# A vision transformer on eight cores: the first two image pairs embedded straight from their pixels, and new orders on every engine

**Trace summary.** The page is one execution under the profiler, slowest core; times in us unless marked ns, Lnnn a source line. Parts: engine busy times, 40 slices in busy tenths (PEclk is TensorE's granted clock), DMA queues, the critical chain, the costliest instruction groups (busy, mean ns, idle before and its releaser), DMA issues.

```text
span 247.0 us, 5574 instructions; the slowest of 8 cores (240.0 to 247.0 us)
## 1 busy us (share of the span) xinstructions
PE 227.8 (92%) x2152; PEld 172.6 (70%) x2152; DVE 154.0 (62%) x412; ACT 130.8 (53%) x249; POOL 100.6 (41%) x99
## 2 busy tenths in 40 slices
PE   7923988989999999999999999999999999989994
PEld 5813865965875976977688587859777676777563
DVE  4530486284486587498667877778588697751081
ACT  2310071065165357766756746864696968855411
POOL 0000150573764358950957197425227205342040
PEclk9975996797999999999999999999999999985599
DMA  6999957995977801599031532200000020000021
GB/s 92 143 140 135 133 82 164 113 140 114 165 133 92 156 23 44 104 138 156 17 103 49 78 92 62 67 3 0 3 0 3 3 65 4 1 3 0 3 65 33
DMA packets 16988, 18.04 MB, mean 73 GB/s; under 512 B 1676, under 2 KB 14464, under 8 KB 16962
## 3 DMA queue, kind: packets, MB, share of 16 engines
q1 hardware_dynamic: 16626, 16.76, 40.1%
q10 hardware_dynamic: 336, 0.93, 2.5%
HBM read 8.62 MB, written 1.61 MB: 41 GB/s over the span
## 4 chain that ended last, share of the span: by engine, by line
PE 80%; DMA 8%; ACT 4%; SPq 2%; DVE 2%; issue 1%; ACTq 1%
PE bank L710 17%; PE bank L824 11%; PE bank L806 9%; DMA x_pack<-x_stage 6%; PE bank L778 5%; PE bank L752 5%; PE bank L808 5%; PE bank L741 5%; PE bank L857 3%; PE bank L837 3%; PE bank L875 3%; PE bank L763 3%; PE bank L865 3%; PE bank L726 3%; DMA pixels<-in_x 2%; PE bank L845 2%
## 5 line engine op out<-in xcount | busy, mean ns | idle before, releaser
L414 ACT ACTIVATE probs<-bank 100x396 f32<-100x396 f32 (+1 forms) x128 | 59.7, 499 | 43.3 <-PE bank L808 42.5
L562 DVE TENSOR_REDUCE row_max<-bank 100x2 fp32r<-100x394 f32 (+1 forms) x128 | 68.4, 561 | 17.9 <-PE bank L778 17.2
L710 PE MATMUL bank<-wtok_sb,x_pack 126*100 126x128 f32 (+1 forms) x320 | 43.2, 293 | 10.1 <-DMA x_pack<-x_stage 9.9
L306 POOL TENSOR_TENSOR rstd<-var,neg_half 100x4 f32<-100x4 f32 (+1 forms) x18 | 17.1, 949 | 80.9 <-DVE var L520 80.9
L710 PEld LDWEIGHTS bank<-wtok_sb,x_pack 126*100 126x100 f32 (+1 forms) x320 | 39.6, 181 | 13.7 <-issue 10.5
L806 PE MATMUL bank<-q_hl,k_hi 32*97 32x198 f32 (+1 forms) x256 | 45.3, 297 | 2.0 <-ACT probs L414 2.0
L201 POOL COPY x_stage<-pixels 84x980 f32<-84x980 f32 (+1 forms) x19 | 33.2, 1757 | 23.9 <-DMA pixels<-in_x 15.8
L778 PE MATMUL bank<-k_hi,q_hl 32*98 32x198 f32 (+1 forms) x256 | 41.6, 286 | 0.7 <-ACT k_hi L395 0.4
L806 PEld LDWEIGHTS bank<-q_hl,k_hi 32*97 32x97 f32 (+1 forms) x256 | 30.4, 163 | 15.1 <-issue 7.6
L808 PE MATMUL bank<-q_max,k_lo 32*97 32x198 f32 (+1 forms) x256 | 39.3, 255 | 0.0
L808 PEld LDWEIGHTS bank<-q_max,k_lo 32*97 32x97 f32 (+1 forms) x256 | 30.8, 166 | 0.0
(11 more groups left out here) (63 smaller groups left out, 320.8 us busy)
## 6 DMA issues: line engine op xcount, KB each, us to landing
pixels<-in_x SPq DMA_DIRECT2D x48, 150.1 KB
x_pack<-x_stage SPq DMA_DIRECT2D x28, 162.4 KB
x_pack<-x_stage SPq DMA_DIRECT2D x14, 129.9 KB
out<-out_sb SPq DMA_DIRECT2D x7, 100.0 KB
out<-out_sb SPq DMA_DIRECT2D x7, 96.0 KB
x_pack<-x_stage ACTq DMA_DIRECT2D x4, 162.4 KB
qkv_sb<-in_qkv_weights SPq DMA_DIRECT2D x1, 320.0 KB, 12.2
wtok_sb<-in_wtok SPq DMA_DIRECT2D x1, 315.0 KB
```

The lines of the kernel that those rows point to most:

```text
L306: nc.gpsimd.tensor_tensor(rstd[i][:, at], var[i][:, at], neg_half[:, at], ALU.pow)\
L414: nc.scalar.activation(probs[m][0:KEYS[kt], kt, j, :], ST[u % 2][0:KEYS[kt], 0:G * W], ACT.Exp, scale=DK ** -0.5).then_inc(exp_ready, 1)
L562: nc.vector.reduce_max(row_max[m][0:rows, qt, 32 * j + DK:32 * j + DK + G], SA[u % 2][0:rows, 0:G * W].rearrange("p (g t) -> p g t", g=G)[ ...
L710: last = mm(psum[0:rows, c:c + D], x_pack[n % 2][0:k, m, t, t0:t0 + rows], wtok_sb[0:k, t, :], start=t == 0, stop=t == STEPS - 1)
```

**Old kernel.**

| | before |
|---|---|
| measured, median of 3 | 248.9 us (247.43 to 249.04) |
| profiled execution, its own time | 248.82 us |
| span of its slowest core (core 1) | 247.0 us |
| spans of the eight cores | 240.0 to 247.0 us |
| mean granted TensorE clock by core | 0.931 (core 1) to 0.972 (cores 0 and 6) |
| PE busy, core 1 | 227.8 us (92%) |
| VectorE, ScalarE, GpSimd busy, core 1 | 154.0, 130.8, 100.6 us |
| DMA from HBM and within the core | 18.04 MB |

**Task.**

```python
patches = img.reshape(Bn, C, N_P, P, N_P, P).transpose(0, 2, 4, 1, 3, 5).reshape(Bn, N_P * N_P, IN_DIM)
tokens = einsum('bsd,hd->bsh', patches, W) + b          # IN_DIM = 3 * 14 * 14 = 588
h = concatenate([cls, tokens], axis=1) + pos            # 197 tokens
n = layernorm(h)
Q, K, V = einsum(n, q_proj) + q_bias, einsum(n, k_proj) + k_bias, einsum(n, v_proj) + v_bias
P = softmax(einsum('bhqk,bhmk->bhqm', Q, K) / D_K ** 0.5)
h = h + einsum('bhqm,bhmk->bhqk', P, V).reshape(b, n, d) @ out_w.T
h = h + (gelu(layernorm(h) @ tril(W1).T + b1) @ tril(W2).T + b2)
```

**Change tried.** Pairs 0 and 1 are no longer packed or hopped. Their embedding reads the pixel tiles directly: 14 matmuls of 42 rows per quarter, one for each pixel column of the patch, where five of up to 126 rows stood; the stationary operand is read with a stride of 14 elements. A second layout of the embedding weights (`wtok_first`, 42 x 14 x 128) is loaded for them into the memory of `x_pack[1]`. The pixel tiles get a margin of zeros at each end, and a third tile (`pixels_beside`) takes the second image of pairs 0 and 1. Loads of pixel tiles now wait for the embeddings of the pairs that used them. The lists of calls of all five engines are new from end to end; of them the starts and, for TensorE, the end are shown.

```diff
-def vit_kernel(nc, x, wtok, token_consts, place_consts, qkv_weights, ffn_weights, b2_rows, out):
+def vit_kernel(nc, x, wtok, wtok_first, token_consts, place_consts, qkv_weights, ffn_weights, b2_rows, out):
     ctx = ExitStack()
...
-        pixels = [sb(f"pixels{p}", [HIGH + ROWS, GRID * IMG]) for p in range(2)]
-        x_stage = sb("x_stage", [HIGH + ROWS, SHIFTS, STEPS, W])
+        pixels = [sb(f"pixels{p}", [2 * ROWS, W * PATCH]) for p in range(2)]
+        pixels_beside = sb("pixels_beside", [ROWS, W * PATCH])
+        x_stage = sb("x_stage", [2 * ROWS, SHIFTS, STEPS, W])
         x_pack = [sb(f"x_pack{p}", [SHIFTS * ROWS, 2, STEPS, W]) for p in range(2)]
+        wtok_first_sb = x_pack[1][0:ROWS, :, :, :].rearrange("p m t w -> p (m t w)")[:, 0:PATCH * D]\
+            .rearrange("p (q d) -> p q d", d=D)
...
+        def pixels_of(n, m):
+
+            return pixels_beside if n < 2 and m == 1 else pixels[n % 2]
+
         def rows_of(n, m):
 
-            first = (HIGH if n == 0 else ROWS) * (m or 0)
-            return slice(first, first + (2 * ROWS if m is None else ROWS))
-
-        def pack_part(copy, n, s, m=None):
-
-            r = rows_of(n, m)
-            return copy(x_stage[r, s, 0:steps(s), 1:SEQ],
-                        pixels[n % 2][r, :].rearrange("p (g q) -> p q g", q=PATCH)[:, s::SHIFTS, :])
-
-        def hop_part(queue, n, s, m):
-
-            return queue.dma_start(x_pack[n % 2][ROWS * s:ROWS * (s + 1), m, 0:steps(s), :],
-                                   x_stage[rows_of(n, m), s, 0:steps(s), :])
...
 
-                arrived = pixels_in[n % 2][m]
-                if n == 2:
-                    for s in range(SHIFTS):
-                        sp.wait_ge(first_packed[m][s], 1)
-                elif n == 3:
-                    for s in range(SHIFTS):
-                        sp.wait_ge(second_packed[s], 1)
-                elif n > 3:
-                    sp.wait_ge(packed, SHIFTS * (n - 3))
+                if n < 2:
+                    arrived = early_in[n][m]
+                    if n == 1 and m == 1:
+                        sp.wait_ge(tok_done, 2)
+                else:
+                    arrived = pixels_in[n % 2][m]
+                    if n < 4 and m == 0:
+                        sp.wait_ge(tok_done, (1, 3)[n % 2])
+                    upto(sp, packed, SHIFTS * (n - 3))
                 for c in range(C):
                     at = rows_of(n, m).start + PATCH * c
                     sp.dma_start(
-                        pixels[n % 2][at:at + PATCH, :].rearrange("p (i w) -> p i w", w=IMG),
+                        pixels_of(n, m)[at:at + PATCH, PATCH:SEQ * PATCH].rearrange("p (i w) -> p i w", w=IMG),
                         x[2 * n + m, c, :, :].rearrange("(i p) w -> p i w", p=PATCH)).then_inc(arrived, 16)
 
+            def load_first_embedding():
+
+                sp.dma_start(wtok_first_sb, wtok_first).then_inc(wtok_first_in, 16)
+
+            def load_tokens():
+
+                sp.dma_start(token_sb[:], token_consts).then_inc(tokens_in, 16)
+
...
-                if n == 1:
+                if n == 2:
                     sp.wait_ge(half_set, 1)
-                    sp.wait_ge(second_packed[s], 1)
-                else:
-                    sp.wait_ge(packed, SHIFTS * (n - 2) + s + 1)
+                sp.wait_ge(packed, SHIFTS * (n - 2) + s + 1)
                 upto(sp, tok_done, ln_count(n - 1))
                 for m in range(2):
-                    hop_part(sp, n, s, m).then_inc(hops_in[n % 2], 16)
+                    sp.dma_start(x_pack[n % 2][ROWS * s:ROWS * (s + 1), m, 0:steps(s), :],
+                                 x_stage[rows_of(n, m), s, 0:steps(s), :]).then_inc(hops_in[n % 2], 16)
 
...
-            load(0, 0); load(0, 1); load_place(); load_embedding(); load_qkv(); load(1, 0); load(1, 1); load(2, 0)
...
+            load(0, 0); load_place(); load_tokens(); load_first_embedding(); load(0, 1); load_qkv(); load(1, 0)
+            load(1, 1); load(2, 0); load(2, 1); load_embedding(); load_ffn(); hop(2, 0); hop(2, 1); load(3, 0)
...
+            inverse_deviation(0, 0, 0); inverse_deviation(0, 0, 1); pack(2, 0); low_part_of_k(0, 0, 0)
+            low_part_of_k(0, 1, 0); low_part_of_k(0, 0, 1); pack(2, 1); inverse_deviation(0, 1); normalise(0, 1)
+            low_part_of_k(0, 1, 1); pack(2, 2); pack(3, 0); pack(3, 1); inverse_deviation(0, 2); normalise(0, 2)
...
-            pack_first(0); hop_first(0); pack_first(1); hop_first(1); keep_xhat(0, 0); q_high(0, 0, 0)
-            k_high(0, 0, 0); pack_second(); q_high(0, 1, 0); k_high(0, 1, 0); keep_xhat(0, 1); k_high(0, 0, 1)
...
-            pack_first(0); pack_first(1); prepare(); place(0, 0); statistics(0, 0, 0); normalise(0, 0, 0); place(0, 1)
-            statistics(0, 0, 1); q_split(0, 0, 0); pack_second(); k_split(0, 0, 0); normalise(0, 0, 1)
...
+            for tile in (pixels[0], pixels[1], pixels_beside):
+                nc.vector.memset(tile[0:ROWS, 0:PATCH], 0.0)
+                last = nc.vector.memset(tile[0:ROWS, SEQ * PATCH:], 0.0)
+            last.then_inc(margins_set, 1)
...
+            prepare(); place(0, 0); statistics(0, 0, 0); normalise(0, 0, 0); place(0, 1); statistics(0, 0, 1)
+            q_split(0, 0, 0); k_split(0, 0, 0); normalise(0, 0, 1); q_split(0, 1, 0); k_split(0, 1, 0)
...
+                if n > 0 and i == 0:
+                    pe.wait_ge(k_raw_ready, qk_count(n))
+                if n < 2:
+                    if n == 0 and i == 0:
+                        pe.wait_ge(margins_set, 1)
+                        pe.wait_ge(wtok_first_in, 16)
+                    if tt == 0:
+                        pe.wait_ge(early_in[n][m], 16 * C)
+                    columns_of = pixels_of(n, m)[0:ROWS, :].rearrange("p (t q) -> p q t", q=PATCH)
+                    for q in range(PATCH):
+                        last = mm(psum[0:rows, c:c + D], columns_of[:, q, t0:t0 + rows], wtok_first_sb[:, q, :],
+                                  start=q == 0, stop=q == PATCH - 1)
+                else:
+                    if n == 2 and i == 0:
+                        pe.wait_ge(wtok_in, 16)
                     if i == 0:
-                        pe.wait_ge(wtok_in, 16)
-                    if tt == 0:
-                        pe.wait_ge(first_hop[m], 16 * SHIFTS)
-                elif i == 0:
-                    pe.wait_ge(hops_in[n % 2], 32 * SHIFTS * ((n + 1) // 2))
-                    pe.wait_ge(k_raw_ready, qk_count(n))
-                for t in range(STEPS):
-                    k = min(SHIFTS, PATCH - SHIFTS * t) * ROWS
-                    last = mm(psum[0:rows, c:c + D], x_pack[n % 2][0:k, m, t, t0:t0 + rows], wtok_sb[0:k, t, :],
-                              start=t == 0, stop=t == STEPS - 1)
+                        pe.wait_ge(hops_in[n % 2], 32 * SHIFTS * (n // 2))
+                    for t in range(STEPS):
+                        k = min(SHIFTS, PATCH - SHIFTS * t) * ROWS
+                        last = mm(psum[0:rows, c:c + D], x_pack[n % 2][0:k, m, t, t0:t0 + rows], wtok_sb[0:k, t, :],
+                                  start=t == 0, stop=t == STEPS - 1)
...
-            fill(44); embed(0, 0); embed(0, 1); fill(4); embed(0, 2); embed(0, 3); turn_xhat(0, 0, 0); fill(2)
-            project_q(0, 0, 0); project_k(0, 0, 0); fill(2); project_q(0, 1, 0); fill(5); project_k(0, 1, 0)
+            fill(35); embed(0, 0); embed(0, 1); fill(2); embed(0, 2); embed(0, 3); turn_xhat(0, 0, 0); fill(2)
+            project_q(0, 0, 0); project_k(0, 0, 0); fill(2); project_q(0, 1, 0); project_k(0, 1, 0)
             turn_xhat(0, 0, 1); scores(0, 0, 0); scores(0, 0, 1); project_k(0, 0, 1); project_q(0, 0, 1)
...
+            scores(0, 0, 2); scores(0, 0, 3); project_k(0, 1, 1); scores(0, 0, 4); project_q(0, 1, 1); scores(0, 0, 5)
+            embed(1, 0); scores(0, 0, 6); scores(0, 0, 7); embed(1, 1); embed(1, 2); transpose_max(0, 0); embed(1, 3)
+            scores_t(0, 0, 0); scores_t(0, 0, 1); project_v(0); scores_t(0, 0, 2); scores(0, 1, 0); scores(0, 1, 1)
+            scores_t(0, 0, 3); scores(0, 1, 2); scores_t(0, 0, 4); scores_t(0, 0, 5); scores(0, 1, 3); scores(0, 1, 4)
+            scores(0, 1, 5); scores_t(0, 0, 6); turn_xhat(0, 1); scores(0, 1, 6); scores(0, 1, 7); project_k(1, 0)
...
+            scores_t(7, 0, 7); scores_t(7, 1, 0); tail_fill(2); weigh_v(7, 0, 0); scores_t(7, 1, 1); weigh_v(7, 0, 1)
+            scores_t(7, 1, 2); scores_t(7, 1, 3); turn_output(7, 0); scores_t(7, 1, 4); scores_t(7, 1, 5)
+            turn_xhat(1, 6); turn_back(7, 0); scores_t(7, 1, 6); scores_t(7, 1, 7); ffn1(6); weigh_v(7, 1, 0)
+            weigh_v(7, 1, 1); ffn2(6, 0); ffn2(6, 1); turn_output(7, 1); tail_fill(2); project_out(7, 0)
+            turn_back(7, 1); tail_fill(2); project_out(7, 1); tail_fill(9); turn_xhat(1, 7, 0); tail_fill(2)
+            ffn1(7, 0); turn_xhat(1, 7, 1); ffn2(7, 0); ffn1(7, 1); tail_fill(2); ffn2(7, 1)
...
```

(110 more changed lines are left out.)

245 lines of the change are left out of this document (59 added, 186 removed).

**Predicted.** TensorE was taken to bound the kernel once pair 0 is embedded. Pair 0 sooner (-4), the stretch between pairs (-3), pair 1 (+5) and clock (-1.5) sum to 3.5 us less: 245.5 us, range 239.5 to 251.5.

**Effect.** The kernel now needs 13.8% more time.

The changed kernel takes 282.34 us (median of 4, 281.49 to 282.84) against 248.52 us before: a ratio of 1.138, 95% interval 1.128 to 1.148. It is 34 us slower, where 3.5 us less was forecast. The four executions of either kernel lie within 1.6 us of each other.

The account below looks back on a forecast made before the run.

Parts of the forecast that it names:

- the early start: Ahead of pair 0: without packing and hop, the first embedding starts near 12 us in place of 22.47, 10 us earlier.
- the stretch between the two pairs: Between pairs 0 and 1: packing on VectorE and ScalarE, fills and the wait for a hop go, about 3 us saved.
- 13.2 us a pair: Embedding of pairs 0 and 1: records at 0.118 us each, 13.2 us a pair in place of 4.7, 8.5 us more each.
- a steadier clock: Ahead of 60 us, where 0.82 was granted in one stretch: a steadier clock should give 1 to 2 us.
- The other side: Pairs 0 and 1: strided read dearer or clock falls under longer embedding, 8 us more, 253 us; slower overall given 0.23.
- new orders as even: Later in the kernel: new orders taken as even, with almost no idle time to win; low clock could move either way several us.

**Why the prediction was wrong.**

**The cause of the 34 us.** Embedding pairs 0 and 1 straight from their pixels takes 28 TensorE records for a quarter of a pair (one image, half of its tokens) in place of 10, and each record took 0.21 to 0.23 us, not the 0.118 us taken for it from the packed embedding of the kernel before. Two things slow it, and either alone costs most of what both cost. The matmuls fill 42 rows of the array, where the packed ones fill up to 126, and under them the granted clock fell from 1.00 to 0.50, though TensorE was busy all the time. And the stationary operand is read with a stride of 14 elements, which holds a record at 0.191 us even at full clock. With 126 rows alone (zeros in the added ones) the kernel took 276.8 us, with a contiguous read alone 275.1, with both 258.5, against 282.3 changed and 248.5 before: 24 of the 34 us. The two kernels with the contiguous read embed the wrong pixels; they price the stride and are no remedy. The other 10 us are lost later, in part by the new orders of the lists, as said below.

**Right: the early start.** The prediction had the first embedding start near 12 us, as nothing but the pixels and 0.56 MB of constants must arrive. It started at 11.8 us, 10.7 us earlier than before.

**Right: the stretch between the two pairs.** About 3 us were to go there with the packing, fills and the wait for a transfer. From the end of pair 0's embedding to the start of pair 1's it was 11.7 us before and 8.6 us after, and 7.7 us in the kernel with both properties of the matmuls (below) taken away.

**Wrong, the step that failed: 13.2 us a pair.** The term multiplied 112 records by 0.118 us, the pace of matmuls with 126 rows and a contiguous stationary operand at full clock, and treated fewer rows and the stride as free. Measured: 24.0 us for pair 0 (11.75 + 12.29) and 25.0 us for pair 1 (6.17 + 6.31 + 6.17 + 6.31). With both properties taken away the same records went at 0.112 us, and pair 1 was embedded at 47.95 us against 48.7 before, in spite of a start 2.4 us later than the changed kernel's. If the later start is taken off, that is 3.1 us sooner than before (an estimate), where 3.5 us were forecast. Up to there the forecast failed by the price of one instruction, not by its account of who waits for whom.

**Wrong: a steadier clock.** One to two microseconds were booked as gained, because the gap in TensorE's work would close. The gap closed and the clock fell, to 0.50 for most of 16 to 80 us, where the kernel before had 0.84 on average. The steps between the embeddings, which had nothing to do with the change, ran at half speed as well in parts.

**The other side was named, but priced too low.** The prediction's strongest case against itself was just this, a dearer strided read or a clock that falls under the longer embedding, at 8 us in all and 253 us. It was 22.7 us: 24.0 and 25.0 us for the two pairs in place of 13.2 each. The strided read's price was the thing to doubt: no row of the kernel before had such an operand. "SBUF — State Buffer" of the Trainium skill, section "Door 1: The DMA port swizzle", says that SBUF is read in lines of 16 bytes, 4 values of fp32, and that an access that crosses to a new line pays a penalty; with 14 elements between values each one is in another line, and the trace agrees: with 126 rows and at full clock LDWEIGHTS, which loads 100 columns of the stationary operand into the array, went from a median of 167 ns contiguous to 288 ns with the stride. The row count is free in that instruction: 126 rows took 167 ns and 42 took 163 in the image read mostly at full clock. "TensorE: Matmul & The Clock Gate" of the Trainium skill, section "LDWEIGHTS (loading the stationary operand)", says so as well. What the 42 rows cost came by way of the clock.

**Wrong in part: new orders as even.** With both properties of the matmuls taken away, 10 us over the kernel before were left, nearly all lost between 60 and 108 us, over which that kernel's slowest core went from 1.0 us ahead of the kernel before to 8.5 us behind (9.5 at its end): TensorE waited up to 5.6 us for pair 3's transfer and then ran at half clock. Giving an early image its own tile, so that the loads of pair 2 went out 8 us sooner, gained nothing (260.5 against 258.5 us). Moving pair 3's load, packing and hops ahead in the lists ended its wait and gave 3 us (255.5 us), and pair 4 then waited 3.3 us. So the new lists of SyncE and GpSimd, which bring these transfers later, are shown as a part of the 10 us. The cause of the other 7 us stays open. In the slowest core of that last kernel they arise mostly from pair 3 on: it was 0.6 us behind the kernel before at pair 3, 2.7 at pair 4, 4.3 at pair 5 and 6.3 at its end, and the new wait of pair 4, with the half clock behind it, is a likely but untested share. The kernels with 126 rows also start their first embedding 2.4 us later than the changed one, as their tiles are cleared first, so the split into 24 and 10 us may be off by as much.

**What to carry to other kernels.**

Fewer steps on the way to TensorE can cost more than they save: price the matmuls that are left by a row with the same rows and the same stride, and where none exists, take the term as unknown. A chain of matmuls that leave most of the array's rows empty can lose the full clock even without a gap; feeding zeros into the empty rows kept it here at almost no cost per record. That is not so for every such matmul: the attention scores of this kernel fill 32 rows, 98 of the changed kernel's 275 records from 150 to 175 us are of them, and the clock is 1.00 there. They stand in short bursts between matmuls of 97 to 128 rows. Which mixtures keep the clock was not tried. When two limits lie on the same instruction, removing one shows little: test both together before either is acquitted.

**What the runs showed of the hardware.**

TensorE's clock fell from 2.4 to 1.2 GHz (1.00 to 0.50 granted) while it was busy without a break with fp32 matmuls of 42 rows, strided or not, in all eight cores of both kernels that had them, between about 14.5 and 18 us, and again in pair 1. The same number of matmuls with 126 rows, 84 of them zeros, kept 1.00 in all eight cores with the contiguous read and in six of eight with the stride; in the other two it fell soon after a wait of 1.4 and 1.8 us, in one of them a second time later, and rose again each time under these same matmuls. And a stationary operand with 56 bytes between its values raised a record's pace from 0.112 to 0.191 us and LDWEIGHTS from 167 to 288 ns at full clock, but the pace not at all at half clock (0.219 us both ways), where a contiguous LDWEIGHTS took 287 ns.
